# Four transformer layers on one core: activation tables asked for ahead of the waits, gated residual kept in its bank, first modulation biases in one transfer

## The chip, the cores and the metric

One core of a Trainium2 chip runs the whole program. The metric is the device time of one execution in microseconds (us). Three executions of the kernel before took 1796.82, 1797.11 and 1798.46 us; the median, 1797.11 us, is the time before. Every reading of the trace below is from one further, profiled execution, and its places are given in us from the first instruction.

Engines are called by the names of the profile: PE multiplies matrices (PEld loads its weights), DVE is the vector engine, ACT the activation engine, POOL the general one, SP only issues transfers.

## The reference

Input is `x` (16 sequences of 128 tokens, 256 channels, float32), a condition vector for each sequence and a context of the same shape as `x`. Four layers follow one another. Each has a self-attention (16 heads of 16 channels), a cross-attention to the context and a two-step feed-forward part of 1024 hidden channels. In layer 0:

```python
m = jax.nn.silu(mod) @ w_ada + b_ada          # 9 vectors of 256 per sequence
h = _ln(x) * (1 + sc_msa) + sh_msa
h = _self_attn(h, w_qkv, b_qkv, w_so, b_so)
x = x + h * g_msa                             # gated residual
h = _ln(x) * (1 + sc_mca) + sh_mca
h = _topk_cross_attn(h, context, w_q, b_q, w_kv, b_kv, w_co, b_co)   # softmax over the 16 best keys
x = x + h * g_mca
h = _ln(x) * (1 + sc_mlp) + sh_mlp
h = _swiglu(h, w_m1, b_m1, w_m2, b_m2)        # silu(a) * b
x = x + h * g_mlp
```

Layers 1 and 2 have a plain softmax in the cross-attention, gates on the self-attention and the feed-forward part but none on the cross-attention, and a tanh-approximated gelu. Layer 3 turns queries and keys (rope), has no gates and uses the exact gelu.

## The kernel before

The work is cut into steps by sequence pair: a pair is two sequences (256 tokens), there are 8 pairs in each of 4 layers, and g = 8 * layer + pair numbers them 0 to 31. Within a g there are three parts: S (self-attention), X (cross-attention), M (feed-forward). A step such as `e.S4` is "softmax exponential of S, group 4 of 8"; groups 0 to 3 belong to the first sequence, 4 to 7 to the second.

All orders are written out by hand. The table `ORDER` lists, for each engine and for each of six stretches of the program, the steps of one round, each with an offset that says how many pairs ahead or behind it runs. So parts of neighbouring pairs are interleaved: while a pair is in its feed-forward part, the next is in its cross-attention and the one after in its self-attention. The engines are held together by counting semaphores alone: before a step its engine waits for the counts that the step needs.

The steps that matter here:

- `t` (PE, L1237) transposes a group of scores into a work bank; `e` (ACT, L878) takes the exponential out of the bank; `V` (PE, L1247) multiplies with the values; there are four work banks in turn, and PE waits for the taker of the bank that it wants.
- `e` waits first for its `t`, then, from group 4 on or at a new part, for the `V` of the unit before, whose probabilities it overwrites.
- `ua` (ACT) applies silu (L905, layer 0) or gelu (L912); `xe` (ACT, L864) is the exponential of the top-k attention; `um` (DVE, L1094) multiplies silu(a) by b.
- ACT's functions lie in tables. Exp, Silu and the two Gelus each need a load of their own (ACT_TABLE_LOAD); Copy and Identity need none. The compiler puts a load right before the first activation that needs it. There are 149 in the program.
- `res` and `mres` (DVE, function `residual`) end a part: L986 multiplies the output of the projection by the gate into the buffer `res`, L988 adds it to the tokens `xr`. Without a gate L988 adds straight from the bank.
- `keep` (POOL, L703 and L706) adds the projection's bias, times the gate, to the same tokens beforehand.
- `norm` (DVE, L1025) normalises, `x_turn` (PE, L1136) transposes, `q`, `k` (PE, L1206) and `v` (PE, L1203) project.
- At the start, the modulation vectors are made in chunks of 512 columns. For chunk n, `mch` (PE, L1163) multiplies, `mo` (DVE, L1038) adds the bias row to the result in `mrow` (two halves, by n even or odd), `mtn` (PE, L1170) transposes it, `me` (ACT, L809, L811) stores it. Chunks 0 to 4 are layer 0's (`EARLY = 5`). Chunks 1, 2 and 4 hold gates as well, so SP stores their rows to memory (L553), and `mo` of chunk n + 2 waits until that store has landed. PE makes `mch.0`, `mtn.0`, `mch.1`, `mch.2`, `mtn.1`, `mtn.2`, `mch.3`, `mch.4`, `mtn.3` and then the first `x_turn`; DVE makes `mo.0` to `mo.4` and then the first `norm`.
- The biases come in 32 KB transfers (`load_mbias`, L532) into two buffers, chunks 0 and 1 early, and each further one once the `mo` of two chunks before is done. SP issues it only after the long row of first loads (weights, tokens, context).

Of the kernel before, what the change touches and what calls it, by code (L numbers as in the profile page):

```python
# [6 lines left out]
ALU = mybir.AluOpType  # L7
# [147 lines left out]
        w_v.S0+1""",  # L155
        """ctx.X0+1 w_v.S0+0 cst.X0-1 w_bo.S0+0 w_xk.X0-1 w_xq.X0-1 w_xo.X0-2 w_bo.X0-1 w_2.M0-3 w_xv.X0-1
        gate.M0-1 w_b.M0-2 cld.X0+1 w_q.S0+1 w_1.M0-2 w_k.S0+1 w_so.S0+0 gate.S0+2""",
        """gate.S0+1 w_v.S0+0 w_xk.X0-1 w_xq.X0-1 w_xo.X0-2 w_bo.X0-1 w_2.M0-3 gate.M0-1 w_b.M0-2 w_xv.X0-1
# [154 lines left out]
def build(nc, dram, out):  # L313
    ctx = ExitStack()
    with ctx:
        def sb(name, shape, dt=F32):
            return ctx.enter_context(nc.sbuf_tensor(name, shape, dt))

        def sem(name):
            return ctx.enter_context(nc.semaphore(name))  # L320
# [35 lines left out]
        oT = sb("oT", [P, KC, T])  # L356
        res = sb("res", [P, 2, C])
        kb = sb("kb", [P, 2, C])
# [4 lines left out]
        def part(size, pattern=None, **sizes):  # L363
            at = taken[0]
            taken[0] += size
            ap = arena[:, at:at + size]
            return ap.rearrange(pattern, **sizes) if pattern else ap
# [17 lines left out]
        lnT = part(4 * C, "p (c n) -> p c n", c=KC)  # L385
        mrow = part(4 * C, "p (b n) -> p b n", b=2)[0:B, :, :]
        mbias = part(4 * C, "p (b n) -> p b n", b=2)[0:B, :, :]

# [18 lines left out]
        s_brow = sem("s_brow")  # L407
        s_ada = [sem(f"s_ada{n}") for n in range(EARLY)]
        s_x = [sem(f"s_x{j}") for j in range(PAIRS)]
        s_half = sem("s_half")  # L410
# [92 lines left out]
        def _(sp):  # L503
# [42 lines left out]
            def chunk_made(n):  # L546

                wait(sp, *chunk_step("mo", n))
                l, c = CHUNKS[n]
                w = C if n == 4 else 512  # L550
                if n in GATED:
                    at = MOD0[l] * C + 512 * c
                    sp.dma_start(mods_dram[:, at:at + w], mrow[:, n % 2, 0:w]).then_inc(s_modst[n % 2], 16)  # L553
                if n + 2 < len(CHUNKS):
                    load_mbias(n + 2)
# [3 lines left out]
            load_ada(0)  # L559
            load_mbias(0)  # L560
            load_x(0)
            load_mbias(1)
            load_ada(1)
            load_part(0, "q")
            load_part(0, "k")
# [12 lines left out]
            for n in range(2):  # L578
                load_piece(n)
            for n in range(EARLY):  # L580
                chunk_made(n)
# [154 lines left out]
        def _(act):  # L736
# [15 lines left out]
            def raw_free(kind, g, a):  # L752
# [3 lines left out]
                if n:  # L756
                    kind0, g0, a0, _ = mine[n - 1]
                    wait(act, "rot", g0, a0, int(kind0 == "ke"))

            def act_step(kind, g, a, i):  # L760
                l, j = divmod(g, PAIRS)
                cfg = LAYER[l]
                b0 = BROW[l]
                if kind in ("h", "ch", "qe", "ke", "ot", "ua", "me", "go"):
                    made = dict(h="x_turn", ch="ctx_turn", qe="q", ke="k", ot="out_back", ua="up", me="mtn", go="grp")[kind]
                    wait(act, made, g, a, i)
                    src = work_bank((made, g, a, i))
# [45 lines left out]
                elif kind == "go":  # L813
                    n = group_no(j, i)
                    if n < N_LN:
                        if n >= 2:
                            wait(act, *chunk_step("mch", LN_CHUNK0 + n // 2 - 1))
                        dst = lnT[:, n % 2, :]
                    else:
                        if n >= N_LN + 2:  # L820
                            act.wait_ge(s_turned[n % 2], 16 * ((n - N_LN) // 2))
                        dst = turned[:, n % 2, :]
# [97 lines left out]
        def _(dve):  # L920
# [50 lines left out]


            res_read = [None, None]

            def residual(src, g, a, q, bank_kind):

                l, j = divmod(g, PAIRS)
                cfg = LAYER[l]
                if applies("keep", l, a, 0, j):
                    wait(dve, "keep", g, a)  # L980
                x = xr[:, 2 * j + q, :]
                if cfg["gate"][a] is not None:
                    if res_read[q]:
                        wait(dve, *res_read[q])
                    res_read[q] = (bank_kind, g, a, q)
                    link(nc.vector.tensor_tensor(res[:, q, :], src, gate[:, a, g % 2, q, :], ALU.mult))  # L986
                    src = res[:, q, :]
                nc.vector.tensor_tensor(x, src, x, ALU.add).then_inc(s[bank_kind], 1)  # L988
# [5 lines left out]
            def dve_step(kind, g, a, i):  # L994
# [33 lines left out]
                elif kind == "mo":  # L1028
                    n = chunk_no(j, i)
                    w = C if n == 4 else 512  # L1030
                    wait(dve, "mch", g, M, i)
                    dve.wait_ge(s_mbias[n % 2], 16 * (n // 2 + 1))
                    if n >= 2:

                        wait(dve, *chunk_step("mtn", n - 2))
                        if mod_stored(n - 2):
                            dve.wait_ge(s_modst[n % 2], 16 * mod_stored(n - 2))
                    nc.vector.tensor_tensor(mrow[:, n % 2, 0:w], work_bank(("mch", g, M, i))[0:B, 0:w], mbias[:, n % 2, 0:w],  # L1038
                                            ALU.add).then_inc(s["mo"], 1)
# [302 lines left out]
```

## Time and profile before

| | |
|---|---|
| median of three runs | 1797.11 us (1796.82 to 1798.46) |
| the profiled execution | 1797.09 us, span 1795.3 us |
| PE busy | 1685.4 us, 94% |
| DVE busy | 1389.2 us, 77% |
| ACT busy | 1088.2 us, 61% |
| POOL busy | 487.2 us, 27% |
| granted PE clock, mean | 0.991 |
| chain that ended last | PE 73%, DVE 16%, issue 5%, ACT 3% |

The span runs from the first to the last instruction; the 1.8 us between it and the execution's time lie around the program. Shares of busy time are means over stages that differ: layer 0 ends near 600 us, layer 2 near 1400 us. The chain that ended last is followed back from the last instruction, at each step to what released it. "Idle before" is the time for which an engine had nothing running before an instruction, with what ended it.

### The profile page before, as it was taken

To read this page: it belongs to the slowest core of one execution; us is meant where nothing else is said; L and a number is where in the kernel's file an instruction comes from. 1 tells how busy PE (TensorE), PEld (TensorE's weight loads), DVE (VectorE), ACT (ScalarE), POOL (GpSimd) and SP (SyncE) were. 2 spreads that over 40 slices of the span, in tenths; PEclk is the share of its full clock that TensorE was granted. 3 is DMA by queue.
4 is the path that set the end of the run, shared out by engine and by line. 5 is a ranking of instruction groups with operands and counts; after the bars stand their busy time and mean duration, and the time that the engine had idled before them with its cause. 6 is when DMAs were issued, how large, how long until landed. Compare 5 with 4: busy or idle time off the path is not lost.

```text
span 1795.3 us, 39335 instructions
## 1 busy us (share of the span) xinstructions
PE 1685.4 (94%) x13963; PEld 1378.8 (77%) x13963; DVE 1389.2 (77%) x4018; ACT 1088.2 (61%) x2280; POOL 487.2 (27%) x515
## 2 busy tenths in 40 slices
PE   4868999999989999999999999999999999999997
PEld 2556777777777788888888888888888888888876
DVE  1799999999999867677776676666677888888862
ACT  1445666777767655665665655566566665666663
POOL 1244554454455221112122222111222221121110
PEclk8989999999999999999999999999999999999999
DMA  7400101221210020000001110000101110000000
GB/s 250 126 12 28 57 19 60 78 66 48 62 28 25 28 65 19 13 19 20 18 28 45 51 42 19 8 19 19 31 19 31 39 30 13 13 13 13 3 11 13
DMA packets 54872, 67.39 MB, mean 38 GB/s; under 512 B 3692, under 2 KB 45929, under 8 KB 54425
## 3 DMA queue, kind: packets, MB, share of 16 engines
q1 hardware_dynamic: 54528, 64.85, 11.6%
q8 instruction: 115, 1.88, 0.4%
q14 instruction: 77, 0.62, 0.1%
q10 hardware_dynamic: 152, 0.04, 0.0%
HBM read 56.27 MB, written 8.60 MB: 36 GB/s over the span
## 4 chain that ended last, share of the span: by engine, by line
PE 73%; DVE 16%; issue 5%; ACT 3%; SPq 1%; DMA 0%; POOL 0%; ACTq 0%; DVEq 0%; POOLq 0%
PE bank L1277 12%; PE bank L1206 12%; PE bank L1288 10%; PE bank L1237 10%; PE bank L1247 7%; PE bank L1226 6%; PE bank L1267 6%; PE bank L1203 5%; PE bank L1254 3%; DVE arena L956 2%; DVE arena L969 2%; PE bank L1136 2%; DVE top L966 2%; DVE top L952 2%; DVE xr L988 2%
## 5 line engine op out<-in xcount | busy, mean ns | idle before, releaser
L1056 DVE TENSOR_REDUCE mx<-bank 128x4 f32<-128x512 f32 x448 | 304.6, 680 | 110.2 <-PE bank L1226 109.3
L878 ACT ACTIVATE arena<-bank 128x512 f32<-128x512 f32 x448 | 249.1, 603 | 192.0 <-PE bank L1237 189.6
L1237 PE MATMUL bank<-const,arena 128*128 128x128 f32 x2048 | 293.4, 277 | 38.8 <-ACT arena L878 16.3
L1060 DVE TENSOR_TENSOR arena<-bank,mx 128x512 f32<-128x512 f32 x448 | 309.8, 692 | 15.5
L1237 PEld LDWEIGHTS bank<-const,arena 128*128 128x128 f32 x2048 | 233.6, 141 | 99.4 <-issue 42.6
L1277 PE MATMUL bank<-arena,wm 128*128 128x256 f32 x1280 | 301.1, 384 | 4.6 <-DVE arena L1094 3.1
L1277 PEld LDWEIGHTS bank<-arena,wm 128*128 128x128 f32 x1280 | 235.1, 191 | 42.2 <-issue 6.5
L1206 PE MATMUL bank<-arena,wa 128*128 128x256 f32 x1024 | 246.2, 384 | 1.9 <-ACT arena L787 1.9
L1288 PE MATMUL bank<-wm,arena 128*128 128x256 f32 x1024 | 233.7, 381 | 4.0 <-ACT arena L878 3.0
L687 POOL TENSOR_TENSOR vare<-mv,const 128x2 f32<-128x2 f32 x104 | 20.3, 195 | 782.8 <-DVE mv L1015 782.8
L1288 PEld LDWEIGHTS bank<-wm,arena 128*128 128x128 f32 x1024 | 190.9, 190 | 33.1 <-ACT arena L878 3.9
L1206 PEld LDWEIGHTS bank<-arena,wa 128*128 128x128 f32 x1024 | 186.7, 191 | 26.7 <-issue 4.1
L884 ACT ACTIVATE arena<-bank 128x512 f32<-128x512 f32 x128 | 77.1, 602 | 153.7 <-PE bank L1247 153.7
L728 POOL TENSOR_SCALAR arena<-arena 128x512 f32<-128x512 f32 x64 | 96.2, 1504 | 198.1 <-DVE arena L969 110.0
L1226 PE MATMUL bank<-arena 32*128 32x256 f32 x2048 | 147.7, 402 | 2.2 <-ACT arena L833 0.9
L787 ACT ACTIVATE arena<-bank,modT 128x128 f32<-128x128 f32 x320 | 119.7, 469 | 46.8 <-PE bank L1136 46.7
L1247 PE MATMUL bank<-arena 128*32 128x128 f32 x4096 | 139.3, 277 | 7.6 <-ACT arena L878 5.6
L1267 PE MATMUL bank<-wa,oT 128*128 128x256 f32 x512 | 134.1, 384 | 3.7 <-ACT oT L896 1.7
L1247 PEld LDWEIGHTS bank<-arena 128*32 128x32 f32 x4096 | 105.0, 110 | 40.6 <-issue 29.6
L1203 PE MATMUL bank<-wa,arena 128*128 128x256 f32 x512 | 124.8, 387 | 9.4 <-DVE xr L988 9.4
L1226 PEld LDWEIGHTS bank<-arena 32*128 32x128 f32 x2048 | 93.1, 185 | 35.5 <-issue 26.6
L844 ACT ACTIVATE arena<-bank,kbias,parity 128x256 f32<-128x256 f32 x192 | 92.6, 565 | 38.4 <-PE bank L1206 38.4
(88 smaller groups left out, 2460.6 us busy)
## 6 DMA issues: line engine op xcount, KB each, us to landing
arena<-mods_dram SPq DMA_DIRECT2D x56, 256.0 KB, 3.5
arena<-in_ctx_dram SPq DMA_DIRECT2D x16, 256.0 KB, 3.7
arena<-cT_dram SPq DMA_DIRECT2D x16, 256.0 KB, 2.7
wm<-in_L_xcond_w_ada_dram SPq DMA_DIRECT2D x4, 512.0 KB, 6.3
xr<-in_x_dram SPq DMA_DIRECT2D x8, 256.0 KB, 7.4
wm<-in_L_xcond_w_m_dram SPq DMA_DIRECT2D x1, 2048.0 KB, 7.4
cT_dram<-arena SPq DMA_DIRECT2D x8, 256.0 KB, 3.3
wa_dram<-arena SPq DMA_DIRECT2D x8, 256.0 KB, 3.8
```

What stands on the lines that cost most here:

```text
L787: ins = nc.scalar.activation(hT[:, a, c, q, :], src[:, (2 * c + q) * T:(2 * c + q + 1) * T], ACT.Identity, bias=modT[:, sh + c, b:b + 1], ...
L878: nc.scalar.activation(p, src[:, :], ACT.Exp, scale=SCALE).then_inc(s["e"], 1)
L1056: link(nc.vector.tensor_reduce(mx[:, r, :], sc, AX.X, ALU.max))
L1060: nc.vector.tensor_tensor(prob[:, r, :, :], sc, mx[:, r, :].unsqueeze(2).to_broadcast([P, HG, T]), ALU.subtract).then_inc(s["c"], 1)
L1203: ins = mm(dst[:, m * C:(m + 1) * C], src[:, c, m, :], wa[:, c, at:at + C], start=c == 0, stop=c == KC - 1)
L1206: ins = mm(dst[:, m * 2 * T:(m + 1) * 2 * T], wa[:, c, at + m * P:at + (m + 1) * P], src[:, c, :, :].rearrange("p s t -> p (s t)"), start= ...
L1226: ins = mm(bank[r][:, c * 2 * T:(c + 1) * 2 * T], qT[rows_, a, c, i, :], kblk[rows_, a, c, i, :, :].rearrange("p e t -> p (e t)"), start=T ...
L1237: ins = turn(dst[:, h * T:(h + 1) * T], prob[:, r, h, :], ident)
L1247: ins = mm(dst[q * DP:(q + 1) * DP, n * T:(n + 1) * T], vaug[:, a, i, h, :], probT[:, r, m, :], start=True, stop=True)
L1267: ins = mm(dst[:, 0:C], oT[:, c, :], wa[:, c, at:at + C], start=c == 0, stop=c == KC - 1)
L1277: ins = mm(dst[:, q * 2 * T:(q + 1) * 2 * T], w1[:, c, col:col + P], hT[:, M, c, :, :].rearrange("p s t -> p (s t)"), start=c == 0, stop=c ...
L1288: ins = mm(dst[:, 0:C], hid[:, f, i * T:(i + 1) * T], w2[:, f, :], start=f == 0, stop=f == FC - 1)
```

## The change

Three edits, and one line of SP's order.

1. **Tables.** ACT remembers which of Exp, Silu and Gelu was used last. At a step that needs another (`e`, `xe`, `ua`), before any of the step's waits, it applies the function to a 128x1 tile of ones and writes `spare`. The compiler then puts the table load before that small activation.
2. **Residual.** The product with the gate is written over the bank that holds the projection, and the sum reads it from there. The buffer `res` and the waits on its earlier readers go away.
3. **First biases.** One transfer of 16 x 2048 brings the biases of chunks 0 to 3 into a place that `lnT` and `turned` use later. Chunk 4's bias is asked for early too, chunk 5's after the first loads; then the old scheme goes on. ACT's first writes to `lnT` wait for `mo.4`.
4. **SP.** In the third stretch, `gate.S0` stands at the head of the round, one pair nearer, instead of at its end, and `w_v.S0` moves behind `cst.X0`.

```diff
-        """ctx.X0+1 w_v.S0+0 cst.X0-1 w_bo.S0+0 w_xk.X0-1 w_xq.X0-1 w_xo.X0-2 w_bo.X0-1 w_2.M0-3 w_xv.X0-1
-        gate.M0-1 w_b.M0-2 cld.X0+1 w_q.S0+1 w_1.M0-2 w_k.S0+1 w_so.S0+0 gate.S0+2""",
+        """gate.S0+1 ctx.X0+1 cst.X0-1 w_v.S0+0 w_bo.S0+0 w_xk.X0-1 w_xq.X0-1 w_xo.X0-2 w_bo.X0-1 w_2.M0-3
+        w_xv.X0-1 gate.M0-1 w_b.M0-2 cld.X0+1 w_q.S0+1 w_1.M0-2 w_k.S0+1 w_so.S0+0""",
...
-        res = sb("res", [P, 2, C])
+        spare = sb("spare", [P, 1])
...
+        early_bias = arena[0:B, taken[0] - 12 * C:taken[0] - 4 * C]
...
-                if n + 2 < len(CHUNKS):
+                if EARLY <= n + 1 < len(CHUNKS) - 1:
                     load_mbias(n + 2)
...
-            load_mbias(0)
+            sp.dma_start(early_bias[:, :], dram["L0_xcond_b_ada"][0:512 * (EARLY - 1)].partition_broadcast(B)).then_inc(s_early, 16)
             load_x(0)
-            load_mbias(1)
             load_ada(1)
+            load_mbias(EARLY - 1)
...
             for n in range(2):
                 load_piece(n)
+            load_mbias(EARLY)
...
+            table = [ACT.Silu, 0]
+
+            def need(func):
+
+                if table[0] != func:
+                    table[0] = func
+                    if table[1]:
+                        act.wait_ge(s_table, table[1])
+                    table[1] += 1
+                    nc.scalar.activation(spare[:, :], one[:, :], func).then_inc(s_table, 1)
+
             def act_step(kind, g, a, i):
...
+                if kind == "xe" or (kind == "e" and not (cfg["topk"] and a == X)):
+                    need(ACT.Exp)
+                elif kind == "ua":
+                    need(cfg["act"])
...
                     if n < N_LN:
+                        wait(act, *chunk_step("mo", EARLY - 1))
...
                 if cfg["gate"][a] is not None:
-                    if res_read[q]:
-                        wait(dve, *res_read[q])
-                    res_read[q] = (bank_kind, g, a, q)
-                    link(nc.vector.tensor_tensor(res[:, q, :], src, gate[:, a, g % 2, q, :], ALU.mult))
-                    src = res[:, q, :]
+                    link(nc.vector.tensor_tensor(src, src, gate[:, a, g % 2, q, :], ALU.mult))
                 nc.vector.tensor_tensor(x, src, x, ALU.add).then_inc(s[bank_kind], 1)
...
-                    dve.wait_ge(s_mbias[n % 2], 16 * (n // 2 + 1))
+                    if n < EARLY - 1:
+                        dve.wait_ge(s_early, 16)
+                        bias = early_bias[:, 512 * n:512 * n + w]
+                    else:
+                        dve.wait_ge(s_mbias[n % 2], 16 * ((n - EARLY + 1) // 2 + 1))
+                        bias = mbias[:, n % 2, 0:w]
```

On ACT, at a place of layer 1 or 2 where the exponentials of the second sequence (`e.S4`) follow the last gelus, the order before is this. `[waits ...]` names the semaphores; `s_V` counts `V`, `s_t` counts `t`.

```order
L912 ACTIVATE arena<-bank,biasT 128x256 [waits s_up]
L912 ACTIVATE arena<-bank,biasT 128x256
L878 ACT_TABLE_LOAD [waits s_V]
L878 ACTIVATE arena<-bank 128x512 [waits s_t]
L893 ACTIVATE oT<-bank,biasT 128x128 [waits s_out_proj,s_out_back]
```

The same place with the change; L933, L899 and L914 are the old L912, L878 and L893.

```order
L933 ACTIVATE arena<-bank,biasT 128x256 [waits s_up]
L933 ACTIVATE arena<-bank,biasT 128x256
L774 ACT_TABLE_LOAD
L774 ACTIVATE spare<-one 128x1 [waits s_table]
L899 ACTIVATE arena<-bank 128x512 [waits s_V,s_t]
L914 ACTIVATE oT<-bank,biasT 128x128 [waits s_out_proj,s_out_back]
```

The load no longer carries the wait for `V`; an instruction has come in between. The number of loads is the same, 149.

On DVE, at the start, the chunks' sums `mo.0` to `mo.4` before (`s_mbias0`, `s_mbias1` are the bias transfers, `s_modst0`, `s_modst1` the stores of gate rows):

```order
L1038 TENSOR_TENSOR arena<-bank,arena 16x512 [waits s_mbias0,s_mch,s_zero]
L1012 BN_STATS stats<-xr 128x6 [waits s_x0]
...
L1038 TENSOR_TENSOR arena<-bank,arena 16x512 [waits s_mbias1,s_mch]
L1038 TENSOR_TENSOR arena<-bank,arena 16x512 [waits s_mtn,s_mbias0,s_mch]
L1038 TENSOR_TENSOR arena<-bank,arena 16x512 [waits s_mtn,s_modst1,s_mbias1,s_mch]
L1038 TENSOR_TENSOR arena<-bank,arena 16x256 [waits s_mtn,s_modst0,s_mbias0,s_mch]
```

And with the change:

```order
L1057 TENSOR_TENSOR arena<-bank,arena 16x512 [waits s_early,s_mch,s_zero]
L1026 BN_STATS stats<-xr 128x6 [waits s_x0]
...
L1057 TENSOR_TENSOR arena<-bank,arena 16x512 [waits s_early,s_mch]
L1057 TENSOR_TENSOR arena<-bank,arena 16x512 [waits s_mtn,s_early,s_mch]
L1057 TENSOR_TENSOR arena<-bank,arena 16x512 [waits s_mtn,s_modst1,s_early,s_mch]
L1057 TENSOR_TENSOR arena<-bank,arena 16x256 [waits s_mtn,s_modst0,s_mbias0,s_mch]
```

The waits for the stores (`s_modst`) stand as before; those for the late biases are gone. PE's and POOL's orders do not change.

## Rows read from the trace of the kernel before

**Rows 1.** The page: busy time of each engine.
```profile
PE 1685.4 (94%) x13963; PEld 1378.8 (77%) x13963; DVE 1389.2 (77%) x4018; ACT 1088.2 (61%) x2280; POOL 487.2 (27%) x515
```
**Rows 2.** Windows: start:end, length, busy us (instructions) of each engine, PEclk, DMA share, GB/s.
```profile
374.00:438.00 64.00, 60.08 (x479) 48.93 (x478) 61.10 (x268) 45.31 (x105) 32.49 (x28) 1.00 0.22 67
680.00:1370.00 690.00, 675.07 (x5822) 567.13 (x5823) 490.35 (x1034) 415.97 (x847) 132.04 (x164) 1.00 0.09 26
1370.00:1660.00 290.00, 288.52 (x2522) 244.54 (x2520) 239.56 (x501) 178.84 (x340) 53.12 (x64) 1.00 0.06 19
```
**Rows 3.** Waits: who waited for whom, us in total, times, longest.
```profile
ACT L878 <- PE bank L1247: 35.9, 25, 2.6
...
PE bank L1237 <- ACT arena L878: 16.3, 25, 1.1
...
PE bank L1203 <- DVE xr L988: 9.4, 12, 0.8
```
**Rows 4.** Timeline, a pair of layer 1: start, us, engine, line, [idle before].
```profile
728.65 1.28 ACT L878 ACT_TABLE_LOAD   x1 [0.98 <-PE bank L1247]
...
729.47 0.66 PE L1237 MATMUL bank<-const,arena 128*128 128x128 f32 x4
...
730.60 0.65 PE L1237 MATMUL bank<-const,arena 128*128 128x128 f32 x4 [0.47 <-ACT arena L878]
...
731.11 1.99 PE L1206 MATMUL bank<-arena,wa 128*128 128x256 f32 x8
```
**Rows 5.** Timeline, the gated sum before the projections of values, layer 1.
```profile
763.67 1.27 POOL L706 TENSOR_TENSOR xr<-xr,kb 128x512 f32<-128x512 f32 x1
763.68 1.54 DVE L988 TENSOR_TENSOR xr<-res,xr 128x256 f32<-128x256 f32 x1
...
765.27 1.99 PE L1203 MATMUL bank<-wa,arena 128*128 128x256 f32 x8 [0.78 <-DVE xr L988]
```
**Rows 6.** Timeline of ACT: the same table load in three neighbouring pairs.
```profile
980.65 1.28 ACT L878 ACT_TABLE_LOAD   x1 [0.98 <-PE bank L1247]
...
1029.57 1.28 ACT L878 ACT_TABLE_LOAD   x1 [0.98 <-PE bank L1247]
...
1079.53 1.28 ACT L878 ACT_TABLE_LOAD   x1 [0.98 <-PE bank L1247]
```
**Rows 7.** Groups by line: count | busy, mean ns of one | idle before.
```profile
L988 DVE TENSOR_TENSOR xr<-res,xr 128x256 f32<-128x256 f32 x112 | 67.1, 599 | 3.8
...
L986 DVE TENSOR_TENSOR res<-bank,arena 128x256 f32<-128x256 f32 x112 | 47.2, 421 | 78.0 <-PE bank L1288 49.9 <-PE bank L1267 27.0
...
L988 DVE TENSOR_TENSOR xr<-bank,xr 128x256 f32<-128x256 f32 x80 | 33.5, 420 | 68.3 <-PE bank L1267 49.2 <-PE bank L1288 18.9
```
**Rows 8.** Timeline of DVE, one pair of layer 0: two of its waits.
```profile
381.77 0.26 DVE L1070 RECIPROCAL rsum<-bank 128x16 f32<-128x16 f32 x1 [0.35 <-PE bank L1259]
...
385.25 0.48 DVE L1094 SCALAR_TENSOR_TENSOR arena<-bank,biasT,arena 128x256 f32<-128x256 f32 x1 [0.49 <-ACT arena L905]
```
**Rows 9.** Windows, line L988 alone, one pair of layer 0: length, DVE busy.
```profile
374.00:438.00 64.00, 3.51 (x6) 1.00 0.22 67
```
**Rows 10.** Timeline of DVE at the start.
```profile
29.87 0.68 DVE L1038 TENSOR_TENSOR arena<-bank,arena 16x512 f32<-16x512 f32 x1 [10.22 <-DMA arena<-in_L_xcond_b_ada_dram]
...
36.55 0.71 DVE L1025 TENSOR_SCALAR arena<-xr,mv,rstd 128x256 f32<-128x256 f32 x2
```
**Rows 11.** Line L553, the four stores of gate rows up to 62 us.
```profile
L553 SPq DMA_DIRECT2D mods_dram<-arena x4: 308/318/418, 22.4 to 54.3; - x4
...
DMA to landing us min/median/max: 1.4/3.5/7.6
```
**Rows 12.** Windows, columns as in rows 2, while PE waits and starts again.
```profile
25.50:35.70 10.20, 5.00 (x11) 1.53 (x12) 1.36 (x2) 0.37 (x2) 0.00 (x0) 0.50 0.27 88
```
**Rows 13.** Timeline of ACT at the start: two short activations in a row.
```profile
15.69 0.20 ACT L811 ACTIVATE modT<-bank 128x32 f32<-128x32 f32 x1 [7.74 <-PE bank L1170]
15.79 0.28 ACT L809 ACTIVATE modT<-bank,one 128x32 f32<-128x32 f32 x1
```

More of the change, by code:

```diff
@@ L408, in build @@
         s_ada = [sem(f"s_ada{n}") for n in range(EARLY)]
+        s_early = sem("s_early")
+        s_table = sem("s_table")
         s_x = [sem(f"s_x{j}") for j in range(PAIRS)]
@@ L970, in top_k_rest @@
                 ins.then_inc(s["rest"], 1)
-            res_read = [None, None]
             def residual(src, g, a, q, bank_kind):
@@ L1037, in dve_step @@
                             dve.wait_ge(s_modst[n % 2], 16 * mod_stored(n - 2))
-                    nc.vector.tensor_tensor(mrow[:, n % 2, 0:w], work_bank(("mch", g, M, i))[0:B, 0:w], mbias[:, n % 2, 0:w],
+                    nc.vector.tensor_tensor(mrow[:, n % 2, 0:w], work_bank(("mch", g, M, i))[0:B, 0:w], bias,
                                             ALU.add).then_inc(s["mo"], 1)
```

## Prediction

> **What bounds the kernel now.** I began with the page's busy times [rows 1]: PE works 1685.4 of 1795.3 us, so all waits of PE together are 110 us, and no edit that leaves PE's work alone can give more. Then the windows by stage [rows 2]. The reader is to see three regimes. In a pair of layer 0 (64.0 us) DVE is busy 61.1 and PE 60.1: DVE bounds. In layers 1 and 2 PE is busy 675 of 690 us and DVE 490: PE bounds, with 15 us of waits. In layer 3 PE is busy 288.5 of 290. So in layer 0 only DVE's time counts, in layers 1 and 2 only what makes PE wait, and in layer 3 there is next to nothing to win. Then the list of waits [rows 3], which names what makes PE wait: 25 times the exponential of ACT (16.3 us), 12 times the sum at L988 (9.4 us). Last the start, where DVE stands 10.2 us for a bias [rows 10].
>
> **The change part by part.** The sum is made against the profiled execution, 1797.1 us (span 1795.3 and 1.8 around it), which is the median of the runs to a tenth.
>
> *Tables.* The same list shows ACT's table loads behind a wait for `V` 25 times, 35.9 us in all, the longest 2.6 [rows 3]: most often once a pair, before `e.S4`. In layers 1 and 2 it looks as in [rows 4]: ACT is idle 0.98 us, the load starts at 728.65 and takes 1.28, the exponential follows, and PE's second group of transpositions starts at 730.60. The first started at 729.47, 1.13 before. Behind the second group PE starts its next step after 0.51 (731.11), and without a wait the second would have followed the first as closely, at 729.98. It is 0.62 late. With the change the load starts when ACT falls idle, at 728.65 - 0.98 = 727.67, ends at 728.95, and the small activation follows. Its price: of two short activations in a row, 0.20 and 0.28 long, the second starts 0.10 after the first [rows 13], so 0.10 (0.28 if nothing overlapped). The exponential then starts at 729.05 instead of 729.95, nine tenths earlier, which is more than the 0.62. All of that goes, 0.62 a time; 16 of the 25 waits are of this kind (0.47 of idle PE each) and lie in layers 1 and 2: 16 x 0.62 = 9.9 us. Two more at the end of layer 3: 1.2 us.
>
> In layer 0 the same load makes PE wait 1.1 us, the longest of its kind [rows 3], in 7 pairs, but there PE is not the bound. I follow it to DVE: PE and then ACT run about 1.1 late, and DVE waits 0.35 for PE (L1259) and 0.49 for ACT's silu (L905) [rows 8]. Both chains move 1.1 earlier, more than either wait, so both waits go: 0.84 a pair. The loads outside those 25 already start at once when ACT gets there; they gain nothing and each pays the small activation. 148 x 0.10 = 15 us on an engine that is idle 39% of the time. I cost it at 0.1 a pair in layer 0, where silu feeds DVE, at 0.6 in the last 100 us, where each engine waits for another, and at nothing elsewhere, because ACT's idle time hides it (179 of 290 us busy in layer 3 [rows 2]). Without that cover it is 0.4 a pair, 3 us in layer 3.
>
> The Trainium skill (ScalarE: Activation LUTs, What ACT_TABLE_LOAD costs) speaks against this part: a switch costs 1283 ns for the load and about 1380 ns for a drain, 2.66 us in all. By that rule a load begun at 727.67 would hold the exponential until 730.33, later than before. The rows agree with the 1.28 but leave no room for a second half: PE went on 1.95 us after the load's start [rows 4], with the exponential done in between.
>
> *Residual.* L988 takes 0.599 on average with both inputs in SBUF and 0.420 with one in a bank [rows 7]. The first mean hides two kinds. In [rows 5] POOL's L706, which reads the same tokens' buffer, starts at 763.67 and L988 at 763.68; L988 ends 1.54 later, when L706 (1.27) has long had its turn, and PE waited for exactly this before the values' projection: 12 times 0.78 [rows 3, 5]. L986 and the ungated L988, each with one input in a bank, have no such tail: 0.421 and 0.420 over 192 of them, while POOL worked 27% of the time. L988 will now be of their kind: 1.54 - 0.42 = 1.12 less where it collides. What is that worth? The trace holds its own trial: the loads of [rows 6] are 48.92 and 49.96 apart. In the first pair PE does not meet that wait, in the second it does. So 1.04 a pair, 12 x 1.04 = 12.5 us. In layer 0 L988 takes 3.51 for six [rows 9] against 6 x 0.42 = 2.52: 0.99 a pair. DVE bounds there, so all of it counts. The instructions right behind L988 read banks or are statistics, and shouldn't inherit the collision.
>
> L986 now writes a bank, and no row of DVE does that. From below: as now, 0.421 [rows 7], or a little less. From above: if it reads and writes its bank by turns, one more pass over 256 columns, which is the 0.26 by which 512 columns (L1038, 0.68 [rows 10]) exceed 256 (0.42). I take 0.421, the row of the same shape and inputs, and keep the other for a rival.
>
> *Layers summed.* Layer 0: 7 x (0.84 + 0.99 - 0.10) = 12.1 us. Layers 1 and 2: 9.9 + 12.5 = 22.4. End: 1.2 - 0.6 = 0.6.
>
> *First biases.* `mo.2` waits for its bias from 19.65 to 29.87 [rows 10]. With the early transfer it runs once its product is there, before 21, and PE goes on to `mch.3` and `mch.4`. What is late next is `mo.3`: it waits for the store of chunk 1's gate rows. SP issues this at 22.4 behind the first loads, and it is the one that needs 7.6 us [rows 11]: it lands at 30.0. The change leaves its place in the queue: two transfers ahead are merged to a larger one, a small one joins, some 80 KB more among megabytes, 0.3 us. So `mo.3` at 30.3, 0.68 long, `mo.4` behind it, the first `norm` at 31.3 instead of 36.55 [rows 10]: 5.2 earlier. The feed-forward weights and the gates are issued behind `mo.4` and move as much. Against that, PE idles from about 23 to 31 and finds its clock at the lower level (1.2 GHz, 0.50), as it did until 35.7 after the wait of before [rows 12]. Then the chunks met the low clock, now the first projections do. Up to 5 us at half speed cost up to 2.5; part of it was paid there before too. I take 0.8. Gain 4.4 us (2.7 to 5.2).
>
> *SP's order.* The gate of one pair, g = 9, is asked for earlier; no chain read above runs through a gate's transfer after the start. Nothing.
>
> **Sum.** 4.4 + 12.1 + 22.4 + 0.6 = 39.5 us. 1797.1 - 39.5 = 1757.6.
>
> **The rivals.**
> 1. *Layer 0 gives nothing.* Another chain (top-k on DVE, masks on POOL, transpositions on PE) takes the place of the one shortened. For it: DVE and PE are both near 95% there [rows 2]. Against: DVE's own busy time falls. 1757.6 + 12.1 = 1769.7.
> 2. *Writing the bank costs 0.26 more.* 48 products in layer 0, all on the bounding engine, 12.5; in layers 1 and 2 the 1.12 saved covers all but 0.1 in 12 places, 1.2. 1757.6 + 13.7 = 1771.3. No row speaks for or against.
> 3. *The first store doesn't queue.* The quickest store took 1.4 us [rows 11]. Then `mo.3` runs at 23.9, 6.4 earlier: 1751.2. Against: the 7.6 was measured at this very place of the queue.
> 4. *A load holds ACT for 1.38 more*, so that one begun early wins nothing: `e.S4` at 730.43 instead of 729.95, 0.48 late. Layers 1 and 2 lose 16 x 0.48 = 7.7 and don't gain 9.9: 1757.6 + 17.6 = 1775.2. This is what the Trainium skill's drain (same section) would do; the rows speak against it.
> 5. *Slower.* The product into its own bank stalls DVE: 48 times in layer 0 on the bound, 12 times on PE's path. From 39.5 / 60 = 0.66 extra each, that is from 1.08 us a product instead of 0.42, the kernel is slower; at 0.8 extra it takes 1797.1 - 39.5 + 48 = 1805.6. For it speaks only that the trace has no such write.
>
> **How the numbers follow.** Forecast 0.57, its own range 1751 to 1764. Rival 1 0.17, rival 2 0.11, rival 3 0.06, rival 4 0.03, rival 5 0.03; 0.03 for gains that come back elsewhere until nothing can be told. The range 1748 to 1773 takes in the first three rivals with the forecast and leaves out a tenth, and with their widths up to two. A change within 0.2% (3.6 us) is about what a measurement can't tell from none: same 0.03, slower 0.03, faster 0.94.
>
> **What would show it.** The loads before `e.S4` carry no wait for `V` and start when ACT falls idle. No L988 takes over 0.45. PE's waits for L878 before a transposition fall from 25 to 2 or 3, those for L988 to none. In layers 1 and 2 pairs come every 48.7 and 48.3 us, in layer 0 every 62.2 instead of 64. At the start DVE's third sum begins before 21, the fourth at 30.3, the first `norm` at 31.3. It is wrong if the product's mean is over 0.45, if layer 0's pairs stay at 64, or if the first `norm` moves by much more or less than 5 us.

## The result, and the profile after

Four executions of the kernel after took 1754.86 to 1757.25 us, median 1756.46; the kernel before took 1797.16 us on the same chip. The ratio is 0.977, with a 95% interval of 0.975 to 0.979. The profiled execution took 1756.02 us (span 1754.2), 41.1 us less than that of before; forecast were 39.5.

The page of the kernel after: busy time of each engine, then the chain that ended last.

```profile
PE 1673.6 (95%) x13963; PEld 1382.8 (79%) x13963; DVE 1369.0 (78%) x4018; ACT 1102.2 (63%) x2428; POOL 482.4 (27%) x515
...
PE 79%; DVE 14%; issue 3%; ACT 1%; SPq 1%; POOL 1%; DMA 0%; DVEq 0%; ACTq 0%; POOLq 0%
```

PE has 81 us of waits left, against 110 [rows 1]. ACT has 148 instructions and 14 us of work more, and its share of the chain fell from 3% to 1%. The same page's groups (count | busy, mean ns of one | idle before):

```profile
L774 ACT ACT_TABLE_LOAD x148 | 189.9, 1283 | 2.6
...
L1002 DVE TENSOR_TENSOR xr<-bank,xr 128x256 f32<-128x256 f32 x192 | 81.0, 423 | 71.6 <-PE bank L1286 48.6
```

One line, L1002, now does what the two forms of L988 did [rows 7], and none of its 192 instances takes over 0.43 us. The product, which now writes its bank, has risen by 8 ns over [rows 7]; from the groups by form:

```profile
L1001 DVE TENSOR_TENSOR bank<-bank,arena 128x256 f32<-128x256 f32 x112 | 48.1, 429 | 65.3 <-PE bank L1307 49.8 <-PE bank L1286 15.1
```

The list of waits (us in total, times, longest) has no row any more of ACT waiting before a table load, and none of PE waiting for L1002 before the values' projection L1222. Of the 25 waits for the exponential before a transposition [rows 3] one is left:

```profile
PE bank L1256 <- ACT arena L899: 0.3, 1, 0.3
```

The place of [rows 4] in the timeline of the kernel after:

```profile
707.33 0.60 PE L1256 MATMUL bank<-const,arena 128*128 128x128 f32 x4
...
708.47 1.28 ACT L774 ACT_TABLE_LOAD   x1
...
709.77 0.20 ACT L774 ACTIVATE spare<-one 128x1 f32<-128x1 f32 x1
709.88 0.58 ACT L899 ACTIVATE arena<-bank 128x512 f32<-128x512 f32 x1
...
710.17 1.09 PE L1256 MATMUL bank<-const,arena 128*128 128x128 f32 x8
...
711.10 1.27 PE L1225 MATMUL bank<-arena,wa 128*128 128x256 f32 x5
```

The load starts as soon as ACT is free, the small activation costs 0.11, and the exponential runs before PE's two groups begin. These now form one row of eight matmuls: from its start to PE's next step 0.93 us pass, against 1.64 before (729.47 to 731.11).

The start, in DVE's timeline after ([idle before], as in [rows 10]):

```profile
19.90 0.68 DVE L1057 TENSOR_TENSOR arena<-bank,arena 16x512 f32<-16x512 f32 x1 [1.04 <-PE bank L1182]
30.88 1.01 DVE L1057 TENSOR_TENSOR arena<-bank,arena 16x512 f32<-16x512 f32 x2 [10.31 <-DMA mods_dram<-arena]
31.82 0.71 DVE L1039 TENSOR_SCALAR arena<-xr,mv,rstd 128x256 f32<-128x256 f32 x2
```

The wait of ten microseconds has not gone. It has moved from the third sum, where the releaser was a bias, to the fourth, where it is the store of the gate rows.

To see where the time came from I took PE instructions at the same place of the program in both traces and subtracted their starts:

| place before, us | start after, us | ahead, us | gained in the stretch |
|---|---|---|---|
| first `x_turn`, 37.41 | 32.69 | 4.7 | |
| first scores, 46.46 | 42.46 | 4.0 | start 4.0 |
| 178 (start of layer 0's rounds) | 174 | 3.9 | -0.1 |
| 620 (layer 0 over) | 604 | 15.8 | layer 0 11.9 |
| 1400 (layer 2 over) | 1360 | 40.7 | layers 1, 2 24.9 |
| 1791 | 1750 | 41.1 | layer 3 and end 0.4 |

Below, "ahead of before" is always such a difference between two profiled executions.

### The profile page after: what moved, and what is told of

Its sections match the earlier page's. It is cut to its first block, busy times and chain, and to the rows that moved or that the text cites. A ratio compares the mean times of both kernels' runs of the same rounds, so it can differ in the third digit from the quotient of the medians.

```text
span 1754.2 us, 39484 instructions
## 1 busy us (share of the span) xinstructions
PE 1673.6 (95%) x13963; PEld 1382.8 (79%) x13963; DVE 1369.0 (78%) x4018; ACT 1102.2 (63%) x2428; POOL 482.4 (27%) x515
## 4 chain that ended last, share of the span: by engine, by line
PE 79%; DVE 14%; issue 3%; ACT 1%; SPq 1%; POOL 1%; DMA 0%; DVEq 0%; ACTq 0%; POOLq 0%
PE bank L1296 12%; PE bank L1225 11%; PE bank L1256 11%; PE bank L1307 11%; PE bank L1245 7%; PE bank L1266 7%; PE bank L1286 6%; PE bank L1222 6%; PE bank L1273 3%; DVE arena L977 2%; PE bank L1155 2%; DVE arena L990 2%; DVE top L973 2%; DVE top L987 2%; DVE arena L1039 1%
## 5 line engine op out<-in xcount | busy, mean ns | idle before, releaser
L899 ACT ACTIVATE arena<-bank 128x512 f32<-128x512 f32 x448 | 247.7, 599 | 198.2 <-PE bank L1256 189.3
L1256 PE MATMUL bank<-const,arena 128*128 128x128 f32 x2048 | 288.5, 277 | 22.5 <-POOL arena L735 10.7
L1002 DVE TENSOR_TENSOR xr<-bank,xr 128x256 f32<-128x256 f32 x192 | 81.0, 423 | 71.6 <-PE bank L1286 48.6
L1222 PE MATMUL bank<-wa,arena 128*128 128x256 f32 x512 | 123.7, 385 | 0.0
```

The source lines that it names most:

```text
L899: nc.scalar.activation(p, src[:, :], ACT.Exp, scale=SCALE).then_inc(s["e"], 1)
L1222: ins = mm(dst[:, m * C:(m + 1) * C], src[:, c, m, :], wa[:, c, at:at + C], start=c == 0, stop=c == KC - 1)
L1256: ins = turn(dst[:, h * T:(h + 1) * T], prob[:, r, h, :], ident)
```

## Experiments

My theory after the result had three parts. The tables and the residual give what they give in separate places, each 0.8 to 1.05 us a pair in layers 1 and 2. In layer 0 both work on DVE's chain. The start is held by the store of chunk 1's gate rows, and further gain lies there. The first four kernels ran on one chip (before there: 1790.34 us, 17 runs, 1787.1 to 1801.1), the next four on a second (1795.19, 1794.0 to 1797.6), the last four on a third (1794.41, 1789.8 to 1800.4).

**The tables alone.** The kernel before with this and nothing else:

```diff
+                if kind == "xe" or (kind == "e" and not (cfg["topk"] and a == X)):
+                    need(ACT.Exp)
+                elif kind == "ua":
+                    need(cfg["act"])
```

> The kernel before with the tables asked for ahead of the waits, nothing else. My theory (three gains that add up, each where its engine bounds): 16 pairs of layers 1 and 2 gain 0.8 us each, 12.6; layer 0 gains 0.7 to 0.85 a pair because DVE's waits for PE (0.35) and for silu (0.49) go, 5 to 6; the end 1. Together 18 to 20 us, 1778. The rival 'layer 0 gained through the sum alone' gives 13 to 14 us, 1783. The rival 'a load holds ACT longer than its 1.28' gives nothing or a loss.

Measured: 1774.87 us (1771.57 to 1775.22), ratio 0.991 [0.990, 0.993]. PE's waits for the exponential before a transposition are gone. In pairs of layers 1 and 2 without a collision of L988 it is 0.79 us faster a pair. Over layers 1 and 2 it is 14.3 us ahead of before; it has ten collisions there and not twelve, so about 12.2 belong to the tables. In layer 0 the gain is 8.2 us (expected were 5 to 6), 1.14 in the pair from 376 us, more than the 0.74 that I had given it. DVE's waits of [rows 8] have both gone there:

```profile
378.08 0.25 DVE L1087 RECIPROCAL rsum<-bank 128x16 f32<-128x16 f32 x1
...
380.94 0.47 DVE L1111 SCALAR_TENSOR_TENSOR arena<-bank,biasT,arena 128x256 f32<-128x256 f32 x1
```

That is the 0.84 of the forecast, and it is worth more than 0.84. Instruction by instruction, the distance to before grows by 0.43 at the first of these two and by 0.57 at the second, each 0.08 more than the idle time that went: the second now starts 0.08 before the one ahead of it ends (380.94, where that one ends at 381.03). Another 0.09 comes behind an L988 that takes 0.55 and not 0.64. That makes 1.09 of the 1.14.

**The residual alone.**

```diff
-                    link(nc.vector.tensor_tensor(res[:, q, :], src, gate[:, a, g % 2, q, :], ALU.mult))
-                    src = res[:, q, :]
+                    link(nc.vector.tensor_tensor(src, src, gate[:, a, g % 2, q, :], ALU.mult))
```

> The kernel before with the gated product written over its bank, nothing else. My theory: the 12 collisions of L988 with POOL in layers 1 and 2 are gone, 1.04 each, 12.5 us; layer 0 gains about 1.0 a pair, 7 us, and the odd collision outside the steady pairs up to 1. Together 19 to 21 us, 1777, with the product at 0.42 us. The rival 'a write to the bank costs more' shows a product over 0.45 and a gain of 6 us or less.

Measured: 1784.38 us (1783.46 to 1784.49), ratio 0.997 [0.9955, 0.998]. Layers 1 and 2 are 12.6 us ahead of before, 12 times 1.05. Layer 0 gives only 2.2 us, 0.52 a pair and not 0.99. DVE's own work over the same instructions of the pair fell by about 0.9 (61.08 to 60.20), but part came back as a wait. The same instruction in DVE's timeline, first before, then with the residual alone:

```profile
400.07 0.26 DVE L1070 RECIPROCAL rsum<-bank 128x16 f32<-128x16 f32 x1 [0.31 <-PE bank L1254]
```

```profile
399.93 0.26 DVE L1066 RECIPROCAL rsum<-bank 128x16 f32<-128x16 f32 x1 [0.72 <-PE bank L1250]
```

DVE comes earlier to PE's product and waits 0.41 longer for it. The 19 to 21 us of the expectation were missed: by the traces the residual alone is 12.7 us ahead, by the medians of this chip 6.0. In the pair from 376 us the two edits add up: 1.14 + 0.52 against 1.67 with all edits. Over layer 0 they add up to 10.4 of 11.9; the missing 1.5 us arises between 570 and 620 us, where layer 1 begins.

**The first biases alone.**

```diff
-            load_mbias(0)
+            sp.dma_start(early_bias[:, :], dram["L0_xcond_b_ada"][0:512 * (EARLY - 1)].partition_broadcast(B)).then_inc(s_early, 16)
```

> The kernel before with the first biases in one early transfer, nothing else. My theory: the first norm comes 4.7 us earlier and 0.7 of that is lost to the low clock in the first projections, so 4.0 us, 1793.1, all of it kept to the end, and the wait for the store of the gate rows stands as in the changed kernel (10 us). The rival 'what the start wins is lost in layer 0, which waits for transfers' gives 0 to 2 us.

Measured: 1787.91 us (12 runs, 1785.26 to 1794.09), ratio 0.999 [0.997, 1.000]; the times alone don't tell it from no change. The trace does: DVE waits 10.27 us for the store,

```profile
30.58 1.01 DVE L1047 TENSOR_TENSOR arena<-bank,arena 16x512 f32<-16x512 f32 x2 [10.27 <-DMA mods_dram<-arena]
```

the first scores come 4.2 us ahead of before, and 4.0 are still there at the end of layer 0. Then something unplanned happens: through layers 1 and 2 this kernel, which has nothing changed there, gains another 7.3 us. The gated sum has a mean of 530 ns, against 599 [rows 7]:

```profile
L992 DVE TENSOR_TENSOR xr<-res,xr 128x256 f32<-128x256 f32 x112 | 59.3, 530 | 3.8
```

Five of its collisions take 1.54 us, not twelve. So the twelve of [rows 3] are not a property of the kernel before.

**The stores first.** The kernel after, with SP issuing the stores of chunks 1 and 2 before the later loads:

```diff
             for j in range(2, PAIRS):
                 load_x(j)
-            for n in range(2):
-                load_piece(n)
-            load_mbias(EARLY)
-            for n in range(EARLY):
+            load_piece(1)
+            for n in range(EARLY - 2, EARLY):
                 chunk_made(n)
```

with `for n in range(EARLY - 2): chunk_made(n)`, `load_piece(0)` and `load_mbias(EARLY)` placed ahead of the `load_x` row.

> The changed kernel with SP issuing the stores of the first gate rows (chunks 1 and 2) ahead of the loads of tokens 2 to 7 and of the two weight pieces, which wait behind them. My theory: the fourth sum of the start waited 10.3 us for a store that stood in the queue behind these loads; with the queue shorter the store lands at 22 to 23, the first norm comes 6 to 7.5 us earlier than in the changed kernel, and PE, which idles less, does not fall to the low clock before the first projections: 1748 to 1751. The rival 'something else is late next' (brows, weights of the projections, gates) gives under 3 us, 1754 to 1756.

Measured: 1747.2 us (1744.65 to 1749.92), ratio 0.976 [0.975, 0.978] to before on its chip. DVE's timeline:

```profile
19.13 0.68 DVE L1059 TENSOR_TENSOR arena<-bank,arena 16x512 f32<-16x512 f32 x1 [1.04 <-PE bank L1184]
22.20 0.68 DVE L1059 TENSOR_TENSOR arena<-bank,arena 16x512 f32<-16x512 f32 x1 [2.39 <-PE bank L1184]
23.07 0.41 DVE L1059 TENSOR_TENSOR arena<-bank,arena 16x256 f32<-16x256 f32 x1 [0.18 <-PE bank L1184]
23.41 0.71 DVE L1041 TENSOR_SCALAR arena<-xr,mv,rstd 128x256 f32<-128x256 f32 x2
```

The fourth sum waits for PE's product and no longer for a transfer: the store, issued at 18.2, landed at 21.7. The first `norm` is 8.4 us earlier than in the kernel after (6 to 7.5 had been expected). The first scores are 10.5 earlier. The 2.1 between is PE's clock. The first projections of both kernels, first after, then with the stores first:

```profile
35.46 5.34 PE L1225 MATMUL bank<-arena,wa 128*128 128x256 f32 x16 [1.36 <-ACT arena L807]
```

```profile
26.58 3.69 PE L1227 MATMUL bank<-arena,wa 128*128 128x256 f32 x16 [1.47 <-ACT arena L809]
```

The same sixteen matmuls take 1.65 us less. In the kernel after PE had idled for 8 us and was granted the lower of its two levels, 1.2 GHz (0.50), as the window shows; with the stores first it kept 1.00 throughout 25 to 33 us.

```profile
32.00:36.00 4.00, 2.24 (x10) 1.68 (x10) 2.68 (x10) 1.88 (x6) 0.89 (x2) 0.50 0.55 164
```

**Both once more, side by side.** The kernel after and the one with the stores first ran again on the second chip.

> The changed kernel once more, beside the kernel before on one chip. In the single-edit runs the kernel before ran between 1787 and 1801 us and the kernel with the biases alone between 1785 and 1794, while the kernel with the residual edit alone stayed within 1.0 us. My theory now: L988 and POOL's L706 start within 0.01 us of one another, and which comes first differs from execution to execution and pair to pair; each collision costs 1.04. So the changed kernel, which has none, gives 1753 to 1758 again, within 3 us, and the kernel before anything from about 1785 to 1801, in the middle near 1790. The rival 'that chip was just faster' moves both by the same 0.4%: 1749.

> The kernel with the stores of the gate rows ahead of the later loads, once more beside the changed kernel. By the traces it is 10.5 us ahead at the first scores (8.4 by the earlier norm, 2.1 because the first projections run at the full clock) and keeps that to the end: 1744 to 1748 where the changed kernel has 1754 to 1758. The rival 'part is lost later' gives a difference under 6 us.

Measured: 1754.8 us (1754.08 to 1756.28) for the kernel after, ratio 0.9775 [0.976, 0.979]; 1748.65 (1745.67 to 1749.15) with the stores first, ratio 0.974 [0.972, 0.975]. That is 6.2 us between medians, though 9.1 between their profiled executions. The last experiment returns to this gap. The kernel before took 1795.19 us here, and its nine runs lay between 1794.0 and 1797.6; the expectation of a middle near 1790 and of 1785 to 1801 did not hold.

**Only one place of the tables.** The kernel after, with the small activation only before `e.S4`:

```diff
-                if kind == "xe" or (kind == "e" and not (cfg["topk"] and a == X)):
-                    need(ACT.Exp)
+                if kind == "xe":
+                    table[0] = ACT.Exp
+                elif kind == "e" and not (cfg["topk"] and a == X):
+                    if (a, i) == (S, R):
+                        need(ACT.Exp)
+                    table[0] = ACT.Exp
                 elif kind == "ua":
-                    need(cfg["act"])
+                    table[0] = cfg["act"]
```

> The changed kernel with the small activation at one place of each pair alone, before the first exponential of the second self-attention sequence (e.S4); every other load stands again right before the activation that needs it. My theory: the gain of the tables lies at this one place, and the small activations elsewhere cost next to nothing, so the same time within 1 us of the changed kernel, perhaps up to 1 us less. The rival 'the other places gave part of layer 0's gain' (ACT's silu and xe loads) makes it 2 to 5 us slower than the changed kernel.

Measured: 1753.52 us (1752.9 to 1753.85), 1.3 under the kernel after on the same chip. Its groups show 30 small activations instead of 148, and the other loads still have next to no idle time ahead:

```profile
L903 ACT ACT_TABLE_LOAD x30 | 38.5, 1283 | 0.5
...
L774 ACT ACTIVATE spare<-one 128x1 f32<-128x1 f32 x30 | 6.1, 203 | 0.3
```

By places, its trace against the kernel after's on that chip is ahead by 0.5 us in layer 0, 0.5 in layers 1 and 2, and 0.5 from 1400 us on. So the 118 small activations that bring nothing cost 1.3 to 1.5 us.

**POOL's sum taken away.** The kernel before, with POOL's L706 adding one column:

```diff
-                    nc.gpsimd.tensor_tensor(x, x, bias, ALU.add).then_inc(s["keep"], 1)
+                    nc.gpsimd.tensor_tensor(x[:, 0, 0:1], x[:, 0, 0:1], bias[:, 0, 0:1], ALU.add).then_inc(s["keep"], 1)
```

> The kernel before with POOL's sum of bias and tokens (L706) cut from 2 x 256 columns to one; it leaves out the bias of the projections in all other columns. My theory: L988 has nothing to collide with and takes 0.42 to 0.43 everywhere, no wait of PE for it is left, and the time is that of the residual edit alone (1783 to 1785 in the runs before) or up to 3 us less, with a spread of 1 to 2 us instead of 14. The rival 'L988 is slow for a reason of its own' (its two operands in one buffer) leaves the 1.54 and the spread as they are.

Measured: 1782.02 us (1778.07 to 1783.04), ratio 0.992 [0.991, 0.9935]. Between 620 and 1400 us it is 12.6 us ahead of before, as much as with the residual edit: all collisions with L706 that took over 1 us have gone, and they were the whole of that edit's worth there. This kernel leaves out the projections' bias in all columns but one. From 178 us to the end of layer 0 it gains 0.1 us, that is nothing. Two things are open: the profiled execution was already 4.9 us ahead of before at 178 us, which was not followed, and the five runs spread over 5.0 us where 1 to 2 had been expected. The gated sum still has instances of 935 ns (ns min/median/max):

```profile
L988 DVE TENSOR_TENSOR xr<-res,xr x112: 424/426/935, 63.9 to 1443.0; 128x256 f32<-128x256 f32 x112
```

In layer 0 the rounds have L988 run into POOL's mask work (L728, L730), not L706. So it is in the kernel before too, as its timeline shows:

```profile
349.83 1.50 POOL L728 TENSOR_SCALAR arena<-arena 128x512 f32<-128x512 f32 x1 [6.08 <-DVE arena L969]
...
350.11 0.61 DVE L988 TENSOR_TENSOR xr<-res,xr 128x256 f32<-128x256 f32 x1
```

**The kernel before, twice more.** Unchanged, one execution each, to count collisions.

> The kernel before, unchanged, looked at once more. My theory: what varies between its executions is how many of L988's additions of 128x256 in layers 1 and 2 start together with POOL's L706 and then take over 1 us more (1.54 against 0.49 us); each costs 1.04 us of span. With n of them the span is 1795 - 1.04*(12 - n), so 7 of them give 1789.8 and 12 give 1795. Rival: the count is always 12 and the spread comes from the granted clock, in which case the span follows the clock's mean and not the count.

> As b_one, a second look at the kernel before. By my theory the span of the two differs by 1.04 us for each collision that one has more than the other, whatever the clock; by the rival the counts are equal and only the clock differs.

Measured: 1798.29 us with 11 collisions in layers 1 and 2, 1794.23 with 9; the execution of [rows 1] has 12. In all of them L706 and L988 start together in 15 pairs. The same pair in two executions, first the one of [rows 1], then the second of these:

```profile
1114.11 1.27 POOL L706 TENSOR_TENSOR xr<-xr,kb 128x512 f32<-128x512 f32 x1
1114.12 1.54 DVE L988 TENSOR_TENSOR xr<-res,xr 128x256 f32<-128x256 f32 x1
...
1115.72 1.99 PE L1203 MATMUL bank<-wa,arena 128*128 128x256 f32 x8 [0.79 <-DVE xr L988]
```

```profile
1113.36 1.55 POOL L706 TENSOR_TENSOR xr<-xr,kb 128x512 f32<-128x512 f32 x1
1113.37 0.43 DVE L988 TENSOR_TENSOR xr<-res,xr 128x256 f32<-128x256 f32 x1
...
1114.02 1.89 PE L1203 MATMUL bank<-wa,arena 128*128 128x256 f32 x8
```

One of the two always waits for the other. Where DVE loses, L988 takes 1.54 us and PE waits; where POOL loses, L706 takes 1.55 and nobody waits for it. Over the 60 such pairs of four executions (the one of [rows 1], these two and the one with the biases alone) there is no third case. Between 680 and 1280 us the second of these executions gains 3.2 us on that of [rows 1], with three collisions fewer: 1.06 each. The Trainium skill (SBUF — State Buffer, SBUF: two separate sides) says that a DVE instruction with two inputs in SBUF and one of GpSimd that reads SBUF exclude each other for the whole instruction, and that the one that starts first goes first. By that rule the loser takes its own time plus the other's, and the pairs agree, up to an overlap of 0.15 us (1.54 against 1.27 + 0.43). Two readings do not fit it: DVE went first also where its record starts up to 5 ns behind POOL's, and in layer 0, in the lines above, L988 starts 0.28 us into L728, takes 0.61 and is done 0.6 us before L728 ends. The measurements decide: L706 and L988 exclude each other, L728 delays L988 by about 0.19 only (the profile's spans on POOL are rough).

As to the whole time, my theory predicted 1.04 a collision whatever else happens, and that fell: the first was not 2.1 but 4.1 us slower than the second. 2.1 of it are the two collisions. Of the rest it lost 1.7 between 502 and 571 us and 0.5 after 1700 us, and was 0.2 ahead otherwise. In the window from 507 to 512 us its granted clock is 0.76, and 1.00 in the execution of [rows 1]:

```profile
507.00:512.00 5.00, 5.00 (x35) 4.07 (x28) 2.95 (x16) 2.00 (x6) 2.72 (x2) 0.76 0.02 3
```

So both views held in part: the count varies, and the clock does too. How much of the spread over many runs is due to which isn't shown. On this chip the nine other runs of the kernel before follow the mean granted clock closely (1789.8 and 1791.3 us at 0.993, 1800.2 and 1800.4 at 0.989). On the first chip they don't: the slowest, 1801.1, has 0.991, the fastest, 1787.1, has 0.992.

**Stores first and one place of the tables.** Both edits together, with the stores-first kernel on the same chip.

> The kernel after, with the stores of the first chunks issued ahead of the later loads (as in f1_store_first) and the table loads drawn ahead only before e.S4, 30 small activations in place of 148 (as in e5_one_place). Theory: the two gains add up, as they lie at different places: 1.3 us under f1_store_first, 1744 to 1748 us, a ratio of 0.973 to the kernel before. Rival: the small activations that are gone stood beside waits of ScalarE in this version, and the time is that of f1_store_first, 1746 to 1749; or slower, if a table load stands in a path again.

> The kernel after with the stores of the first chunks issued ahead of the later loads, once more, on the chip of f2_both: 1745 to 1749 us, 6 to 9 us under the kernel after as measured elsewhere. By the theory for f2_both it is 1.3 us slower than that one; by its rival the same.

Measured: 1745.84 us (1743.47 to 1745.89) for both, ratio 0.972 [0.970, 0.975]; 1746.29 (1745.09 to 1750.86) for the stores alone, ratio 0.973 [0.970, 0.976]. The medians differ by 0.45, which is too little to confirm a sum of the two gains. The traces suggest why. First both edits, then the stores alone: PE's products for chunks 1 and 2, at the start.

```profile
16.39 5.73 PE L1188 MATMUL bank<-wm,condT 128*16 128x512 f32 x8
```

```profile
15.70 3.60 PE L1184 MATMUL bank<-wm,condT 128*16 128x512 f32 x8
```

The same eight matmuls take 2.1 us more in this execution; most of them stand 0.85 us apart and not 0.43. That is PE's clock at its lower level. In the kernel before, the four matmuls of this kind from 31.20 us stand 0.85 apart while the granted clock is 0.50 [rows 12]. A window from 15 to 22 us reads 1.00 here, but the record of the granted clock has no entry before 20.7 us in this execution (before 14.3 in the other), and a window reads 1.00 where there is none; the distances fall to 0.43 where the record begins. So with both edits the clock rose 6.4 us later. The profiled execution of the kernel after on the second chip had the same late rise (20.5 us; third sum at 21.92, not 19.90) and its first `x_turn` came no later for it (32.30, not 32.69), because the wait for the store covered it. With the stores first nothing covers it. This would explain why its runs on the second chip lie at two levels, near 1745.7 and 1748.9, and why the medians there showed only 6.2 of 9.1 us; only the executions that were profiled show it. From the first scores to the end, without the start, both edits gain 39.7 us on before, and the stores alone 37.9, 37.0 and 36.5 in three traces. The last of these has a granted clock of 0.71 from 1710 to 1720 us, where the first has 1.00. Against the first, the one place of the tables is worth 1.8 us, by one trace of each.

## Where the prediction was right and where not

The time was right, 1757.6 against 1756.46, and the loads, the collisions of layers 1 and 2 and the start went as forecast. How layer 0 gains from the residual did not, and several sizes were off and partly cancelled. That the sum came out 1.1 us from the measured time is in part luck.

- *Tables, layers 1 and 2.* Right: the load starts when ACT is free, with no drain behind it, and PE's waits go. The term of 0.62 was mis-sized; it is 0.79, so 16 x 0.79 = 12.6 and not 9.9 (12.2 by the trace of the tables alone). The wrong step was "behind the second group PE starts its next step after 0.51, and without a wait the second would have followed the first as closely". Undelayed, both groups take 0.93 together: 1.64 - 0.93 = 0.71; the last 0.08 I have not traced.
- *The small activations.* Forecast were 0.1 a pair in layer 0, 0.6 at the end and nothing elsewhere, 1.3 us in all. By one trace each they cost 0.5, 0.5 and, in layers 1 and 2, 0.5: "because ACT's idle time hides it" did not hold there, though the sum came out.
- *Residual, layers 1 and 2.* 12 x 1.04 = 12.5 forecast; 12.6 measured with that edit alone. The trial inside the trace [rows 6] gave the right price. Wrong was the silent step behind it, that twelve is the count. It is one execution's draw: 12, 11, 10, 9 and 5 were seen. The medians of the kernel before on the other three chips were 1790.3, 1795.2 and 1794.4 us, so that the result was measured beside 1797.2 is luck. On the first chip of the experiments the residual was worth 6.0 us by medians.
- *Layer 0.* The sum of 12.1 was right (11.9), its two terms were not. The tables' 0.84 - 0.10 a pair was 1.14; the residual's 0.99 was 0.52. In the forecast that is 5.2 and 6.9 us over the layer, measured alone 8.2 and 2.2, and 1.5 more came with both. The step that failed is "DVE bounds there, so all of it counts": DVE's work fell by nearly as much, but a wait for PE grew by 0.41. Rival 1 had said this of the whole stage; it is true of one term. The reason for the gain was wrong in part as well: in layer 0's rounds L988 runs into the masks (L728, L730) and not into L706.
- *Writing the bank.* 429 ns, against 421 taken. Rivals 2 and 5 asked for 0.26 and 0.66 more.
- *Start.* Third sum at 19.90 (forecast before 21), the next at the store's landing, late next as forecast. It came 0.6 later than forecast (30.88, not 30.3), because SP issued the store at 23.6 and not 22.4; the 0.3 us for what was put ahead of it was too little. The clock took 0.7 (0.8). So 4.0 for 4.4. Rival 3 didn't hold, but the stores first showed that it describes what can be had.
- *End.* 0.4 where 0.6 was forecast, but 1.3 in the execution of the kernel after on the second chip. In the first, a window near 1725 us has a granted clock of 0.83. Which of these is typical two profiles can't say.
- *SP's order.* No trace showed it as a wait; it was not tried apart.

PE's waits for the exponential fell to one (forecast two or three), pairs come every 48.56 us in layer 1 and 48.12 in layer 2 (48.7 and 48.3 forecast), and 62.2 in layer 0, as forecast.

## What to carry to other kernels

A wait that repeats in most pairs but not in all can be a race between two engines, and its count in one trace is then a draw: look what the other engine's instruction takes in the pairs where the wait is missing, and price the edit by several executions. Before pulling a transfer's wait out of the start, follow what is late next to the place where its transfer is issued; here moving two stores ahead of loads that nobody needed yet gave 6 us more by medians, 9 by traces. Draw a table load ahead only where it stands behind a wait: here the 30 before `e.S4` brought the gain, and the other 118 cost 1.3 us. Before you read a clock of 1.00 at the start of a trace, check it against the distances of equal matmuls.

## What the hardware showed that I had not expected

L706 and L988, which start within 0.013 us of one another, exclude each other, and which goes first turns with a few nanoseconds. In all 60 pairs POOL went first where DVE started 5 to 13 ns behind it, and DVE went first where it started 0 to 5 ns behind. For the kernel before this decides about 1 us in each of 15 pairs. Its 17 runs on one chip spread over 14 us, and the five with the residual edit over 1.0 us; but its nine runs on another chip spread over 3.7 us only, so the draw does not vary alike everywhere.

Short drops of PE's granted clock within the program (0.76 in a window of 5 us, 0.71 in one of 10 us) cost 1.6 and 1.8 us, in single executions and at different places. Both come right behind a short lull of PE (busy 1.16 us of 505 to 507 us, 0.67 of 1712 to 1714 us). But with the same lull (1.16 and 0.63) other executions of the same two kernels kept 1.00, so the lull alone does not decide it.

When PE's clock first rises differs from execution to execution: by the distances of the first matmuls and the record's first entry, between 14.0 and 20.7 us. The later rise made the same eight matmuls take 5.73 us and not 3.60.
